# Layer 3 of a two-tile pair moved half a pair later in a DLRM tower kernel

### What does this kernel compute?

```python
e = stack([tbl_f[ids[:, f]] for f in range(26)], axis=1)      # 2048 x 26 x 128
combined = concatenate([dense[:, None, :], e], axis=1)        # 2048 x 27 x 128
inter = einsum('bfd,bgd->bfg', combined, combined)[:, IU0, IU1]   # 351 per sample
h = concatenate([dense, inter, dense], axis=1)                # 607
h = maximum(h @ W_top1 + b_top1, 0)                           # 512, layer 1
h = maximum(h @ W_top2 + b_top2, 0)                           # 256, layer 2
y = h @ W_top3                                                # 1,   layer 3
```

### What does the change do?

In a pair from the third on, TensorE no longer runs layer 3 of the pair before it at its end. It runs it in the next pair, after that pair's ninth selection and before its sixth quad. VectorE's result copy moves along: it now stands after the one-hot for the following pair's first selection and before the first ReLU of layer 1. Only in the last pair does a second copy remain at the end.

```diff
@@ TensorE, pair(): i is the pair @@
                     for k in selections(q, first, second) if not first else ():
                         select(i, k, first, second)
 
+                if not (first or second):
+                    layer3(i - 2, both)
                 if second:
                     pe.wait_ge(s_weights, 96)
                     pe.wait_ge(s_wdense, 1)
@@
                         layer2(i - 1, both, (q - 2,))
                         if not last:
                             select(i + 1, q)
-                    if q == NQ - 1 and not (first or last):
-                        layer3(i - 1, both)
@@ VectorE, pair(): ahead of this stand make_onehot(i, 4..8) and make_onehot(i + 1, 0) @@
                     dve.wait_ge(s_weights, 96)
                     nc.vector.tensor_tensor(wdense[:, :], wdense[:, :], wagain, ALU.add)\
                              .then_inc(s_wdense, 1)
+                if not second:
+                    result(i - 2, 2 * (i - 2), own)
                 for m in range(M1):
                     relu1(i - 1, own, m)
                     if m % 2 == 1 and not last:
@@
                     relu2(i - 1, own, m)
                     if m == 0 and not last:
                         make_onehot(i + 1, 1 - b, HELD - 1)
-                result(i - 1, 2 * (i - 1), own)
+                if last:
+                    result(i - 1, 2 * (i - 1), own)
```

### Where does the old version spend its time?

One profiled execution on the slowest core, in us unless ns is written; L12 is line 12 of the kernel. 1 busy time (PEld: TensorE's weight loads), 2 busy tenths in 40 slices (PEclk: granted clock), 3 DMA queues, 4 the chain that ended last, 5 costly groups with the idle time before them and its releaser, 6 DMA issues.

```text
span 378.9 us, 9717 instructions
## 1 busy us (share of the span) xinstructions
PE 346.3 (91%) x3968; PEld 316.3 (83%) x3968; DVE 204.3 (54%) x157; ACT 161.4 (43%) x314; POOL 262.3 (69%) x278
## 2 busy tenths in 40 slices
PE   1998876788998999989998999999998999899996
PEld 1887866786898989988898989898898989898796
DVE  5759684672367544572358635663458436741122
ACT  1156552851228532573238422662338422754310
POOL 5777778777777777777777777777777777775000
PEclk9999896896999999999999999999999999999999
DMA  8998246564252642455253723365154324251230
GB/s 201 291 269 316 72 91 192 112 177 166 57 102 68 152 132 67 91 122 169 55 105 76 182 83 84 74 142 153 48 107 87 94 54 88 63 120 50 39 59 22
DMA packets 66355, 43.88 MB, mean 116 GB/s; under 512 B 51713, under 2 KB 56408, under 8 KB 66204
## 3 DMA queue, kind: packets, MB, share of 16 engines
q1 hardware_dynamic: 56068, 25.48, 27.9%
q0 software_dynamic: 8704, 17.84, 18.1%
q10 hardware_dynamic: 1560, 0.24, 0.4%
HBM read 37.78 MB, written 5.76 MB: 115 GB/s over the span
## 4 chain that ended last, share of the span: by engine, by line
PE 76%; DMA 8%; DVE 4%; issue 4%; SPq 3%; ACT 3%; ACTq 1%; DVEq 0%
PE p_sel L411 32%; PE p_gram L433 15%; PE p_mlp L454 10%; PE p_turn L369 7%; PE p_mlp L491 6%; DMA prods<-in_table 4%; PE p_mlp L448 3%; DMA square<-prods 2%; DVE low L692 2%; DVE onehot L713 2%; DMA pairs_h<-square 2%; ACT feats L603 1%; SPq L267 1%; PE p_mlp L503 1%; SPq L203 1%
## 5 line engine op out<-in xcount | busy, mean ns | idle before, releaser
L341 POOL DMA_INDIRECT rows<-in_table,index x272 | 261.7, 962 | 84.7 <-issue 80.8
L713 DVE TENSOR_TENSOR onehot<-ids_all,p_rows 128x2048 fp32r<-128x2048 int32 x72 | 163.0, 2283 | 39.2 <-PE p_sel L411 32.0
L411 PE MATMUL p_sel<-onehot,high 125*128 125x256 f32 x528 | 138.0, 299 | 16.4 <-ACT feats L603 8.8
L411 PE MATMUL p_sel<-onehot,low 125*128 125x256 f32 x528 | 132.1, 288 | 0.0
L411 PEld LDWEIGHTS p_sel<-onehot,high 125*128 125x128 f32 x528 | 103.3, 196 | 19.8 <-issue 12.4
L411 PEld LDWEIGHTS p_sel<-onehot,low 125*128 125x128 f32 x528 | 103.7, 196 | 0.3
L580 ACT ACTIVATE feats<-p_turn 128x512 f32<-128x512 f32 (+1 forms) x80 | 80.6, 1007 | 53.5 <-PE p_turn L369 52.4
L618 ACT ACTIVATE prods<-p_gram 118x416 f32<-118x416 f32 x64 | 33.5, 525 | 86.7 <-PE p_gram L433 80.8
L433 PEld LDWEIGHTS p_gram<-feats 128*54 128x54 f32 x2048 | 56.3, 132 | 14.0 <-issue 11.5
L603 ACT ACTIVATE feats<-p_sel 128x128 f32<-128x128 f32 x144 | 45.0, 446 | 44.3 <-PE p_sel L411 36.0
L433 PE MATMUL p_gram<-feats 128*54 128x52 f32 x2048 | 61.9, 217 | 1.2 <-ACT feats L580 1.2
(11 more groups left out here) (46 smaller groups left out, 129.8 us busy)
## 6 DMA issues: line engine op xcount, KB each, us to landing
ids_all<-in_ids_t SPq DMA_DIRECT2D x25, 256.0 KB, 4.2
square<-prods SPq DMA_DIRECT2D x62, 87.8 KB
rows<-in_table,index POOLq DMA_INDIRECT x272
pairs_h<-square SPq DMA_DIRECT2D x14, 117.0 KB
weights<-in_table SPq DMA_DIRECT2D x3, 448.0 KB
prods<-in_table SPq DMA_DIRECT2D x3, 448.0 KB
ids_all<-in_ids_t SPq DMA_DIRECT2D x1, 1152.0 KB
ids_all<-in_ids_t SPq DMA_DIRECT2D x6, 128.0 KB
```

The costliest lines, as they stand in the source:

```text
L341: pool.indirect_dma_start(out=rows[a][:, f, :], out_offset=None, in_=tables[f], in_offset=bass.IndirectOffsetOnAxis(ap=index[:, (2 * i + a ...
L411: mm = pe.matmul(p_sel[bank][:, half * PAIR:half * PAIR + PAIR], part[k][0:VP, c, :], hot, start=(c == 0 and part is high), stop=(c == VC ...
L713: nc.vector.tensor_tensor(onehot[k % RING][:, :, :], at, of, ALU.is_equal).then_inc(s_onehot, 1)
```

### How long did it take before?

| what | value |
|---|---|
| median of 3 runs | 378.35 us (377.87 to 382.43) |
| the profiled execution | 381.15 us, span in the profile 378.9 us |
| TensorE matmul (PE) busy | 346.3 us, 91% of the span |
| TensorE weight load (PEld) busy | 316.3 us, 83% |
| GpSimd (POOL) busy | 262.3 us, 69% |
| VectorE (DVE) busy | 204.3 us, 54% |
| ScalarE (ACT) busy | 161.4 us, 43% |
| TensorE steps in the chain that ended last | 76% |
| result copy (L730) | 9 copies, mean 160 ns |
| granted TensorE clock, 40 slices, tenths | 9999896896999999999999999999999999999999 |

### What was expected?

TensorE was taken to bound the kernel; 8.2 us of waits in five pairs, plus 0.1 (last pair), less 1.1 (DMA), plus 0.4 (ScalarE's copies) gave 7.6 us more: 386.0 us, range 383.8 to 388.3.

### Faster or slower?

New time over old: 1.0335, so slower.

The kernel with the change takes 392.96 us (median of 10 runs, 389.19 to 397.53). The kernel before took 380.24 us in the 10 runs beside it. The ratio is 1.0335, with a 95% interval from 1.0279 to 1.0391: slower by 12.7 us, outside the range of the prediction. Experiment 4 has a second profile of the same kernel, at 389.2 us of span. The kernel before had a median of 378.35 us in its first 3 runs and has 380.24 us over the 10, which is 1.9 us of the distance to the predicted time and not an effect of the change.

A forecast was written before the change was run, and what follows sets the result against it.

The forecast's parts named there:

- Main cause: TensorE's layer 1 waits for VectorE's copy, now behind a one-hot that starts after the ninth selection: new wait of 1.6 us.
- The wait's size: Layer 1 comes 2.45 us later, less 0.80 us of layer 3: 1.65 us in pairs 2 to 6, 8.2 us.
- waits for the DMA: Layer 1's waits for its DMA, 1.1 us in all, disappear in the new wait for the copy.
- The clock: TensorE's clock should hold across the new gap, since it already idles 1.3 us once a pair at full speed.
- The prediction's own price for the case: If the new gap did lower TensorE's clock, the time would be some 10 us more.
- ScalarE at the pair's start: Some 0.4 us may be lost where the next pair's first quads catch up with ScalarE's copies.
- The way to the other side: Shorter waits later in the pair take back the whole new wait, DMA waits gone too: about 377.5 us.

The follow-up runs named there:

- Experiment 4: The kernel with the change, unedited, profiled once more beside the kernel with five useless matmuls in the gap: 391.55 us, ratio 1.0317 to the kernel before.

### Why was the prediction right in its direction and too low in its size?

The prediction was 386.0 us, within 383.8 to 388.3, a rise of 7.6 us by a new wait of TensorE. The kernel measured 392.96 us against 380.24 us in the same comparison, a rise of 12.7 us. The miss of 7.0 us is 1.9 us from the kernel before, which the prediction took at 378.35 us, and 5.1 us from the change. The main cause of the rise is what was forecast; the largest part of the miss is a fall of TensorE's clock, which the prediction put at nothing.

**Main cause: right.** The prediction said that a late result copy would make TensorE wait. The kernel is slower because VectorE's small result copy now stands behind a 2.29 us one-hot that can't start before the ninth selection ends, and because layer 1, which writes the same PSUM bank, waits for that copy. With the copy alone moved ahead of the one-hot, and layer 3 left in its new place on TensorE, the kernel took 380.83 us against 378.96 us before the change (ratio 1.0055). With layer 3 in its old place and only the copy put behind the one-hot, it took 392.33 us (ratio 1.0351), as slow as the whole change. The copy's place in VectorE's order is the cost; the move of layer 3 costs only the 2 us, or 0.55%, that stay when the copy comes early.

**The wait's size: right.** The prediction had layer 1 start 2.45 us later, less 0.80 us of layer 3 saved at a pair's end, so 1.65 us in each of five pairs, 8.2 us in all. The trace has it start 2.37 us later (2.81 against 0.44 us from the first weight load behind the ninth selection), so 1.57 us and 7.9 us in all. The 1.1 us of waits for the DMA that brings the dot products went away, as the prediction said.

**The clock: wrong, and the largest miss.** The prediction said that the clock should hold, since TensorE already sat idle for 1.3 us once a pair at full clock. It didn't hold: the granted clock was 0.50 for layer 1's first block in three of five pairs of one profile and two of five in another, and each such pair took about 45.2 us in place of 43.6 us. With five useless matmuls in the gap (the same late copy, the same start of layer 1) the clock stayed full in all five, and the kernel took 388.36 us against 391.55 us without them, 3.2 us less. That is 9.2 us over the kernel before (379.20 us in the same comparison); counted as a rise over its 378.35 us, the range went up to 9.9 us. The failed step is thus the argument from one gap to another, which put the clock at 0 us: it measured 3.3 us in the profile with two falls and 4.9 us in that with three. The new gap is only a little longer than the one that never lowered the clock (1.49 us without a weight load and 1.26 us without a matmul, against 1.3 and 1.0 us), and a still longer one, 2.33 us in the kernel with layer 3 in its old place, lowered it in only one pair of five. The prediction's own price for the case, some 10 us, was too high as well: at 1.63 us each, even a fall in every pair would cost 8.2 us. The Trainium skill, in the page "TensorE: Matmul & The Clock Gate", section "What's actually happening", says that the clock gate of TensorE follows how busy the array has been of late and that its counting runs on its own, whenever the kernel starts; by that rule the same gap may fall on either side from one pair or run to the next, and here the traces agree, with three, two and, for a longer gap, one fall in five.

**ScalarE at the pair's start: foreseen, but mis-sized.** The prediction gave 0.4 us in all to TensorE catching up with ScalarE's copies. It was 0.41 us ahead of each of four pairs (a pause of 0.58 us of the weight loads against 0.17 us) and 0.12 us ahead of a fifth, 1.8 us in all. Layer 3 had stood between the tenth quad and the dot products that need it, and its 0.8 us were not wholly a saving when it left.

The measured terms add up to the stretch of pairs 2 to 6, which took 209.1 us before and 221.0 us in the second profile of the change, 11.9 us more: 7.9 us of the wait, less 1.1 us of DMA waits, 1.8 us of ScalarE's copies, and 2 x 1.63 = 3.3 us of the clock make 11.9 us. With the three falls of the first profile they make 13.5 us, and the stretch was 13.4 us longer there. By other kernels the same 11.9 us split into 211.1 - 209.1 = 2.0 us that stay when the copy comes early, 217.8 - 211.1 = 6.7 us for the late copy at full clock, and 221.0 - 217.8 = 3.2 us for the clock.

**The way to the other side, the wait taken back later in the pair: it did not happen.** Apart from those waits for the DMA, no later wait of TensorE shrank: the five for ScalarE in the selections are 6.3 us in all, before and after. VectorE makes its one-hots earlier at the pair's end, and that bought nothing, as the prediction said.

### What carries over to other kernels?

When work moves on the engine that sets the pace, look at where its partner on the other engines moves in their order: a 0.16 us copy behind a 2.3 us operation is a 2.3 us operation to whoever waits for the bank. A small instruction at the end of a block may also be what hides the hand-over behind it, so the gap that it leaves isn't all gain. And price a new idle gap of TensorE twice, once for its length and once for a fall of the clock with a chance between none and all, since the time it costs then differs from pair to pair.

### What did the runs show that was not expected?

The clock after a gap is not told by the gap's length alone. TensorE's wait for ScalarE ahead of the fifth selection of a pair, 1.0 us without a matmul, never lowered it in the profiles of before and of the change; the wait of 1.26 us ahead of layer 1 did in five pairs of ten over two profiles; and the longer one there (2.1 us without a matmul, with layer 3 in its old place) did in one of five. In the two profiles of the change the falls came in every other pair, 2, 4 and 6 in one and 3 and 5 in the other. Ahead of the gap in front of layer 1 TensorE does one-column matmuls (layer 3, 128x1) and four transposes; with layer 3 in its old place only the four transposes stand there, and the falls were fewer. One profile does not show that this is the reason; whether what TensorE does ahead of the gap or the time at which the gap comes decides stays open.
